# An eight-core transformer kernel: the first group's maxima rows sent from ScalarE's queue, the statistics of X's second half computed earlier, and the turns of the maxima later

### What does this kernel compute?

```python
x = x + _L0_xattn_ref(_layernorm(x, axis=-1), ctx_1024, ...)      # x: (2, 1024, 256)
# inside, self-attention first:
q = jnp.einsum('bsd,hde->bhse', q_in, Wq)
k = jnp.einsum('btd,hde->bhte', k_in, Wk)
v = jnp.einsum('btd,hde->bhte', v_in, Wv) + bv[None, :, None, :]
scores = jnp.einsum('bhse,bhte->bhst', q, k) * scale
scores = jnp.where(mask, scores, -jnp.inf)
p = jax.nn.softmax(scores, axis=-1)
o = jnp.einsum('bhst,bhte->bhse', p, v)
```

### Which lines change?

It has four parts. The three row DMAs of each half of the first group are issued by ScalarE's queue, at the place of "neg" in its program, and no longer by SyncE's; the loads behind them in SyncE's queue stay in order. The statistics of X's second half are taken by VectorE ahead of the copies of the first half's transposes, and GpSimd copies one weight to its by-row layout between the two powers instead of both after the first. When the first group's pack is loaded, the query part no longer waits for the keys' store. The second half's turn is at unit 9 instead of 7, while the last maxima of its group stay at unit 5 (in the first group they end there instead of at unit 6), and the turn of the first half comes one maximum later.

```diff
--- before.py
+++ after.py
@@ -80,7 +80,7 @@
 
 
 
-NEG_AT, PV_LAG, OUT_AT, STEP_WEIGHT, ROW_WEIGHT, EARLY_MAXIMA = 7, 3, 3, 600, 100, 8
+LAST_MAX_AT, NEG_AT, PV_LAG, OUT_AT, STEP_WEIGHT, ROW_WEIGHT, EARLY_MAXIMA = 6, 9, 3, 3, 600, 100, 8
 EVAC_AT, HALF_OUT_AT, CONTEXT_AT, CONTEXT2_AT, NORM_AT, TURN_AT, QUERY_AT, QUERY_PARTS_AT, MASKS_AT = 18, 21, 2, 1, 28, 42, 45, 45, 1
 
 PROJ_STEPS = 8 + 1 + TPB // 2
@@ -129,12 +129,12 @@
     places = {}
     units = len(STEPS) * GRP
     steps_work = [STEP_WEIGHT + 512 * (c + 1) - max(P * tt, 512 * c) for tt, c in STEPS for _ in range(GRP)]
-    for u in range(NEG_AT):
+    for u in range(LAST_MAX_AT):
         rest = half_order(0, 1)[EARLY_MAXIMA:]
-        places[(0, u)] = rest[len(rest) * u // NEG_AT:len(rest) * (u + 1) // NEG_AT]
+        places[(0, u)] = rest[len(rest) * u // LAST_MAX_AT:len(rest) * (u + 1) // LAST_MAX_AT]
     for m in range(1, GROUPS):
         maxima = half_order(m, 0) + half_order(m, 1)
-        window = [(m - 1, u) for u in range(NEG_AT, units)] + [(m, u) for u in range(NEG_AT - 1)]
+        window = [(m - 1, u) for u in range(LAST_MAX_AT, units)] + [(m, u) for u in range(LAST_MAX_AT)]
         work = [ROW_WEIGHT + P * (st + 1) for _, _, _, st in maxima]
         done, passed = 0, 0
         total = sum(steps_work[u] for _, u in window)
@@ -143,7 +143,7 @@
             while done < len(maxima) and sum(work[:done + 1]) * total <= passed * sum(work):
                 places.setdefault((n, u), []).append(maxima[done])
                 done += 1
-                if done == len(maxima) // 2 + 2:
+                if done == len(maxima) // 2 + 3:
                     places[(n, u)].append(("neg", m, 0))
         assert done == len(maxima)
     return places
@@ -849,6 +849,13 @@
                 eng.wait_ge(plain_ready, 4 * PLAIN.index((name, i // 4)) + i % 4 + 1)
             else:
                 eng.wait_ge(ln_ready, 4 * SCALED.index((name, i // 4)) + i % 4 + 1)
+
+        def write_rows(eng, n, half):
+
+            eng.wait_ge(mparts_ready, 2 * n + half + 1)
+            for r in range(3):
+                eng.dma_start(PACKQ[n % SLOTS][ROWS + r:ROWS + r + 1, half, :, :].rearrange("o j (t s) -> o (j t) s", s=P),
+                              mparts[32 * half:32 * half + 16, n % 2, r, :]).then_inc(mrows_in[half][n % SLOTS], 16)
 
         def load_rows(eng, c):
             eng.wait_ge(xmparts_ready, c + 1)
@@ -1475,8 +1482,11 @@
                 once, twice, full = ROWS - HD, TRIPLE, [HD, 3, 512 * GRP]
                 for dst, src in ((queries[0:TRIPLE], q.rearrange("c e s -> e c s")),
                                  (queries[twice:once], q[0:2]),
-                                 (queries[once:ROWS], q[0]),
-                                 (keys[0:TRIPLE], k[0].unsqueeze(1).broadcast_to(full)),
+                                 (queries[once:ROWS], q[0])):
+                    sp.dma_start(dst, src).then_inc(pack_in[half][n % SLOTS], 16)
+                if n == 0:
+                    sp.wait_ge(parts_out[2 * half + 1], 16)
+                for dst, src in ((keys[0:TRIPLE], k[0].unsqueeze(1).broadcast_to(full)),
                                  (keys[twice:once], k[1].unsqueeze(0).broadcast_to([2, HD, 512 * GRP])),
                                  (keys[once:ROWS], k[2])):
                     sp.dma_start(dst, src).then_inc(pack_in[half][n % SLOTS], 16)
@@ -1488,8 +1498,7 @@
             for half in range(2):
                 for w in range(2):
                     store_half(w, half)
-                for w in range(2):
-                    sp.wait_ge(parts_out[2 * half + w], 16)
+                sp.wait_ge(parts_out[2 * half], 16)
                 load_half_pack(0, half)
             for w in range(2):
                 store_parts(0, w, GRP * HD)
@@ -1533,16 +1542,14 @@
                     for rows, _, part in PACK_ROWS:
                         for b in range(B):
                             sp.dma_start(YKEYS[rows, :, b, 0:T], src[part, b]).then_inc(ykeys_in, 16)
-                for half in range(2):
-                    sp.wait_ge(mparts_ready, 2 * n + half + 1)
-                    for r in range(3):
-                        sp.dma_start(PACKQ[n % SLOTS][ROWS + r:ROWS + r + 1, half, :, :].rearrange("o j (t s) -> o (j t) s", s=P),
-                                     mparts[32 * half:32 * half + 16, n % 2, r, :]).then_inc(mrows_in[half][n % SLOTS], 16)
-                    if (n, half) == (0, 0):
-                        for w in range(2):
-                            sp.wait_ge(parts_out[6 + w], 16)
-                        load_pack(2)
-                        later_loads()
+                if n == 0:
+                    for w in range(2):
+                        sp.wait_ge(parts_out[6 + w], 16)
+                    load_pack(2)
+                    later_loads()
+                else:
+                    for half in range(2):
+                        write_rows(sp, n, half)
                 if 1 <= n < GROUPS - 2:
 
                     arrived(sp, ("score", n - 1) + LAST_SCORE)
@@ -1680,6 +1687,8 @@
             for op, n, *at in attention_plan():
                 if op == "project":
                     project(0, *at)
+                elif op == "neg" and n == 0:
+                    write_rows(act, 0, at[0])
                 elif op == "score":
                     tt, c, j = at
                     key = ("score", n, tt, c, j)
@@ -1913,8 +1922,8 @@
                 v.scalar_tensor_tensor(out=lean[:, lo:hi], in0=mv[:, lo:hi, 0:1].rearrange("p i o -> p (i o)"), scalar=-1.0,
                                        in1=rstd[:, lo:hi], op0=ALU.mult, op1=ALU.mult).then_inc(lean_ready, 1)
 
-            def statistics(src, tiles):
-                for i in tiles:
+            def statistics(src, tiles, left=None):
+                for i in left or tiles:
                     ins = v.bn_stats(stats[:, i, :], src[:, i, :])
                 link(ins)
                 for i in tiles:
@@ -1946,14 +1955,19 @@
                                            op0=ALU.mult, op1=ALU.add).then_inc(ln_ready, 1)
 
             batches = [list(range(4 * k, 4 * k + 4)) for k in range(CHUNKS)] + [list(range(TILES, TILES + OWN))]
-            for k in range(CHUNKS):
-                dve.wait_ge(x_in[k], 16)
-                layernorm(X, H, batches[k])
-                if k == 0:
-                    for i in batches[0]:
-                        arrived(dve, ("t_in", i))
-                        released(v.tensor_copy(TR[:, :, P * i:P * i + P],
-                                               PS[:, uses[("t_in", i)][0], 0:D].rearrange("p (k s) -> p k s", k=KC)), ("t_in", i))
+            dve.wait_ge(x_in[0], 16)
+            statistics(X, batches[0])
+            dve.wait_ge(x_in[1], 16)
+            for i in batches[1][:3]:
+                v.bn_stats(stats[:, i, :], X[:, i, :])
+            lean_of(batches[0])
+            statistics(X, batches[1], batches[1][3:])
+            for i in batches[0]:
+                arrived(dve, ("t_in", i))
+                released(v.tensor_copy(TR[:, :, P * i:P * i + P],
+                                       PS[:, uses[("t_in", i)][0], 0:D].rearrange("p (k s) -> p k s", k=KC)), ("t_in", i))
+                if i == 1:
+                    lean_of(batches[1])
 
             loaded(dve, "bv1")
             def project(b, step):
@@ -2588,12 +2602,10 @@
             wqkv = a["wqkv"].rearrange("(k p) e f -> p k e f", p=P)
             for name, k in NORMS[:CHUNKS]:
                 power(name, k)
-                if k == 0:
-                    for w in range(2):
-                        loaded(pool, ("wq1", "wk1")[w])
-                        g.tensor_copy(BYROW[w].rearrange("p (n e h) -> p n h e", e=HD, h=GRP),
-                                      W6[:, w * KC * D:(w + 1) * KC * D].rearrange("p (n h e) -> p n h e", h=GRP, e=HD)).then_inc(by_row_ready, 1)
-                    pool.wait_ge(by_row_ready, 2)
+                loaded(pool, ("wq1", "wk1")[k])
+                g.tensor_copy(BYROW[k].rearrange("p (n e h) -> p n h e", e=HD, h=GRP),
+                              W6[:, k * KC * D:(k + 1) * KC * D].rearrange("p (n h e) -> p n h e", h=GRP, e=HD)).then_inc(by_row_ready, 1)
+                pool.wait_ge(by_row_ready, k + 1)
                 if (name, k) == ("in", CHUNKS - 1):
                     link(g.memset(VEXT[:, :, :, HD:HD + 1], 1.0))
                     link(g.memset(negm, 0.0))
```

### What does the profiler show before the change?

One profiled execution on the slowest core, in us unless ns is written; L12 is line 12 of the kernel. 1 busy time (PEld: TensorE's weight loads), 2 busy tenths in 40 slices (PEclk: granted clock), 3 DMA queues, 4 the chain that ended last, 5 costly groups with the idle time before them and its releaser, 6 DMA issues.

```text
span 609.9 us, 8701 instructions; the slowest of 8 cores (598.4 to 609.9 us)
## 1 busy us (share of the span) xinstructions
PE 531.3 (87%) x3059; PEld 312.2 (51%) x3059; DVE 358.7 (59%) x802; ACT 233.7 (38%) x514; POOL 183.7 (30%) x272
## 2 busy tenths in 40 slices
PE   7789089989897897789998999969799998998998
PEld 3336054343342233434468776544444767685798
DVE  3396066877787448424563857534457697874364
ACT  2520025656665670431761624206256013003162
POOL 4930024232322326040272531272023018208010
PEclk9788658999999899996598999979799999999888
DMA  7367530015020007280000000763403500002000
GB/s 203 90 179 206 141 104 18 1 30 153 3 41 2 1 27 131 72 167 20 1 1 1 2 1 0 250 114 93 66 3 107 171 0 1 1 1 70 0 1 18
DMA packets 31514, 37.97 MB, mean 62 GB/s; under 512 B 10458, under 2 KB 27888, under 8 KB 30832
## 3 DMA queue, kind: packets, MB, share of 16 engines
q1 hardware_dynamic: 31184, 34.28, 22.7%
q0 software_dynamic: 288, 3.15, 1.5%
HBM read 30.33 MB, written 6.79 MB: 61 GB/s over the span
## 4 chain that ended last, share of the span: by engine, by line
PE 62%; DVE 21%; issue 7%; ACT 5%; DMA 3%; SPq 1%; POOL 1%; DVEq 0%; ACTq 0%; POOLq 0%
PE PS L880 57%; DVE negm L2173 4%; DMA ARENA<-xq_parts 2%; DVE ARENA L2408 2%; ACT ARENA L1697 1%; DVE ARENA L2240 1%; DVE H L1928 1%; DVE H L1936 1%; DVE stats L1918 1%; PE PS L1070 1%; PE PS L1201 1%; DVE H L1945 1%; DMA xq_parts<-ARENA 1%; DVE TRL L2063 1%; DVE QOWN L2408 1%
## 5 line engine op out<-in xcount | busy, mean ns | idle before, releaser
L880 PE MATMUL PS<-ARENA 128*17 128x512 f32 (+13 forms) x840 | 145.2, 463 | 23.9 <-issue 15.4
L1697 ACT ACTIVATE ARENA<-PS 128x512 f32<-128x512 f32 (+3 forms) x192 | 84.0, 495 | 95.4 <-PE PS L880 93.8
L2173 DVE TENSOR_REDUCE negm<-PS 128x1 f32<-128x128 f32 (+7 forms) x128 | 89.9, 751 | 39.9 <-PE PS L880 39.1
L880 PE MATMUL PS<-identb 128*128 128x512 bf16 x365 | 90.4, 398 | 9.5 <-DVE ARENA L2081 3.0
L880 PEld LDWEIGHTS PS<-ARENA 128*17 128x17 f32 (+4 forms) x840 | 42.0, 100 | 94.2 <-issue 58.4
L2523 POOL TENSOR_SCALAR_AFFINE_SELECT ARENA<-ARENA 128x128 f32<-128x128 f32 x128 | 37.6, 299 | 144.2 <-ACT ARENA L1697 142.0
L2496 POOL TENSOR_TENSOR rstd<-var,halves 128x4 f32<-128x4 f32 (+1 forms) x17 | 18.2, 1070 | 163.4 <-DVE var L1923 92.4
L880 PEld LDWEIGHTS PS<-identb 128*128 128x128 bf16 x365 | 35.8, 101 | 56.5 <-issue 14.1
L880 PE MATMUL PS<-WQKVP,TRR 128*128 128x512 f32 x144 | 45.6, 398 | 1.1 <-DVE ARENA L2408 1.1
L880 PE MATMUL PS<-ARENA,W 77*17 77x512 f32 (+2 forms) x152 | 37.9, 493 | 3.0 <-issue 1.6
L1611 ACT ACTIVATE H<-X,lean,rstd 128x256 f32<-128x256 f32 x32 | 16.7, 592 | 58.8 <-DVE lean L1913 58.7
(11 more groups left out here) (279 smaller groups left out, 889.1 us busy)
## 6 DMA issues: line engine op xcount, KB each, us to landing
ARENA<-in_w SPq DMA_DIRECT2D x2, 2048.0 KB, 13.8
ARENA<-qk_parts SPq DMA_DIRECT2D x16, 192.0 KB
ARENA<-in_wqkv POOLq DMA_DIRECT2D x2, 1536.0 KB, 13.6
ARENA<-qk_parts SPq DMA_DIRECT2D x16, 128.0 KB
ARENA<-in_wf SPq DMA_DIRECT2D x2, 1024.0 KB, 9.8
BC<-in_bcast SPq DMA_DIRECT2D x1, 1792.0 KB, 19.7
qk_parts<-ARENA SPq DMA_DIRECT2D x2, 768.0 KB, 11.1
xq_parts<-ARENA SPq DMA_DIRECT2D x4, 384.0 KB, 4.8
```

The source lines that it names most:

```text
L880: return nc.tensor.matmul(o, lhsT, rhs, start=start, stop=stop, **kw)
L1697: ins = nc.scalar.activation(PROB[GRP * (step % 2) + j][:, 0:w], PS[:, uses[key][0], 0:w], ACT.Exp, scale=HD ** -0.5)
L2173: ins = v.tensor_reduce(negm[:, n % 2, at_column:at_column + 1], PS[:, bank:bank + 2, :].rearrange("p b s -> p (b s)")[:, 0:P * (st + 1)], ...
```

### What were the times without the change?

| | |
|---|---|
| median of 3 runs | 612.19 us |
| the profiled execution, its own time | 612.02 us |
| its span (slowest core) | 609.9 us |
| spans of the cores | 598.4 to 609.9 us |
| PE busy | 531.3 us (87%) |
| DVE busy | 358.7 us (59%) |
| ACT busy | 233.7 us (38%) |
| POOL busy | 183.7 us (30%) |

### What did the forecast say?

TensorE was taken to set the pace where the change acts, except for one hole of 14.82 us. The sum was 612.2 - 14.8 - 2.8 - 0.7 - 3.0 + 2.5 = 593.4 us, range 586 to 600 us.

### Did it help?

Change in run time: -2.7%.

The changed kernel took 595.75 us (median of 4 runs, 594.93 to 598.27) against 612.23 us: a ratio of 0.9725, 95% interval 0.9681 to 0.9769. The profiled execution's slowest core has a span of 593.9 us (before 609.9).

The account below looks back on a forecast made before the run.

Parts of the forecast that it names:

- The hole of 14.8 us ahead of the first score goes: TensorE idle before the first score: maxima rows issued from ScalarE's queue land ahead of 58 us, removing the whole wait, minus 14.8.
- The statistics moved up, minus 2.8 us: Before the projections: second half's lean, normalized tiles and transpose copies come earlier, so the 24 projection matmuls start 2.8 us earlier.
- The queries loaded without waiting for the keys' store, minus 0.7 us at most: First group's pack load: the query part no longer waits for the keys' store, minus 0.7 us at most, an estimate.
- The clock after the hole, minus 3.0 us: TensorE from 76 to 100 us, granted clock 0.61: without the hole it runs faster until VectorE sets it, minus 3.
- 2.5 us given back by ScalarE's issue and the wait for BC: ScalarE's exponentials stand behind the second half's rows and their issue, and VectorE waits for BC: plus 2.5.
- The later turns of the maxima into rows, about 0: Second half's later turn saves TensorE short waits but brings rows close to first use in the other groups: about 0.

### Why was the prediction right or wrong?

The forecast was 593.4 us (586 to 600); 595.75 us was measured. Its largest term was right, and that carried it. But that it came so near is partly luck. All terms of the forecast lie up to the end of attention and add up to 18.8 us; there the gain was 13.7 us (last exponential at 212.23 us instead of 225.97, medians of the cores). A part of the rest came from stages that the change doesn't touch.

**The hole of 14.8 us ahead of the first score goes: right in size, its mechanism only in part.** The main cause of the outcome is that the first half's three rows of maxima (4 KB each), which the first score needs, are issued at 46.6 us, 11 us ahead of the load of the broadcast vectors (BC, 1792 KB), and no longer at 55.6 us, 0.5 us behind it. They land before TensorE has ended its other work, and the first score moved from 76.16 to 61.67 us (median of the cores), 14.5 us; with the rows alone moved to ScalarE's queue it stood at 61.44 us. The forecast read the hole as the rows landing behind BC in the same queue. In the kernel before they did: the third row took 18.7 us and landed 0.4 us after BC. But the queue and the order in it are not what decides. With BC put behind the rows in that queue, the first score still stood at 71.68 us: a row issued 0.64 us ahead of BC landed 12.4 us after its issue. With the rows in ScalarE's queue and BC already in flight they took 11.8 us. With the rows early in SyncE's own queue they landed within 3.0 us, and the first score stood at 61.40 us. So while the 1792 KB of BC are under way, rows of 4 KB are slow whichever of the two queues issues them; what saves them is to be issued well ahead of it. The Trainium skill, page "DMA: Bandwidth & Descriptors", section "Issuing engines are not separate DMA queues", says that DMAs of the scalar, sync and gpsimd engines run on the same 16 DMA engines and interleave; the 11.8 us agree with that.

**What the prediction did not see: the same order would have held the second half's rows.** With the first half's rows sent early by SyncE itself, the kernel took 0.9959 of before (0.9922 to 0.9997), since SyncE reached the second half's rows only at 91.9 us, behind the third pack and the later loads, and TensorE then waited 11.67 us. In the kernel before this wall was hidden: TensorE was so late that the second half's rows were ready at 89.97 us and issued at 90.00 us. The gain needs both halves out of that order.

**The statistics moved up, minus 2.8 us: wrong.** The step took it that the second half's lean (minus the mean times the inverse spread, which the normalized tiles wait for), its tiles and ScalarE's copies of its transposes would all come earlier, and that the first half would not suffer. The lean came earlier, at 12.09 us instead of 14.83. But the statistics of the second half wait 1.67 us for their X ahead of the first half's lean in VectorE's order, so the first projections start at 13.88 us instead of 11.96 (cores with X at the same time). ScalarE's copies stand behind the casts of these projections and start at 21.16 us instead of 19.53, and the 24 projection matmuls at 22.95 us instead of 21.72. With the statistics put back in the changed kernel the first score stood at 60.43 us against 61.67: nothing was won there.

**The queries loaded without waiting for the keys' store, minus 0.7 us at most: not seen.** No run has it alone. With the rows alone moved the first score stood at 61.44 us, with all four parts of the change at 61.67 us; so the statistics and this load, 3.5 us in the forecast, brought nothing together.

**The clock after the hole, minus 3.0 us, and 2.5 us given back by ScalarE's issue and the wait for BC: their net near, neither seen by itself.** The granted clock did rise, from 0.61 to 0.86 between 76 and 100 us. VectorE's wait for BC was 0.88 us, ScalarE issued the second half's rows in 1.80 us, and the wait of TensorE for ScalarE right behind that issue was 0.69 us. The net of both was put at -0.5 us. From the first score to group 1's first exponential it went from 46.61 us to 45.54 us with the rows alone moved, and to 44.76 us with the old turns kept in the changed kernel: -1.1 to -1.9 us. By the last exponential of attention this is gone again (150.13 us before, 151.09 and 150.98 us in these two, 150.27 us in the changed kernel). How much of it is the clock, and so whether 3.0 us was the right size for it, stays open; the waits that can be seen are below the 2.5 us.

**The later turns of the maxima into rows, about 0: right as far as the runs can tell, but only one of its two reasons was seen.** With the turns of both halves and the places of the maxima put back as before, the way from the first score to the last exponential took 150.98 us, in the changed kernel 150.27 us, and single cores differ by more. That the later turn brings the rows close to their first use came true: TensorE waits for them three more times, 0.6 to 1.3 us each, which it never does with the turns undone. Short waits saved elsewhere were not shown.

**Not foreseen: 5 us in the last stage.** The slowest core of before took 58.77 us from its last expert projection to the end at a granted clock of 0.84, that of after 53.73 us at 1.00. In the profiled executions of all the other kernels, all eight cores took 53.7 us, so this is no effect of the change. Cores 4 to 7 of before would have ended near 604.9 us without it, and core 1 at 606.7 us would have been the slowest instead of 609.9 us: an estimate from the spans of that execution, by which some 3 of the 16 us between the two profiled executions are not the change's. Whether the other timed executions of before had it too was not measured.

### What carries over to other kernels?

When a small DMA is late, read two times apart: when its queue issued it, and how long it took to land. Here the rows were ready at 45.4 us and stood for 10 us in an in-order queue behind waits and bulk loads. That alone would have cost nothing, by an estimate: issued by 57 us and landing in 2 to 3 us, they would have been in place before TensorE ran out of work at 61 us. But it put them beside a large transfer, and there the last of them took 18.7 us. Before counting a removed wait as won, look for the next item in the same queue that the earlier schedule will ask for sooner. Work put ahead of another in an in-order engine brings its own wait with it. And when two schedules are compared by a mark in the trace, take a mark that the change doesn't itself move: here the second half's turn in group 1 stands two score units later in the changed kernel. From the first score to it, the changed kernel took 53.68 us and the one with the turns undone 51.61 us, yet to group 1's first exponential they took 45.43 and 44.76 us.

### What did the runs show of the hardware?

DMAs of 4 KB took 2.0 to 3.0 us to land when SyncE issued them while BC (1792 KB) was not in flight (the second half's rows of the kernel before, and the first half's rows sent early in its queue). Beside BC's load the third of three took 12.4 to 14.0 us when issued some 0.6 us ahead of it in the same queue, 10.1 to 13.3 us from another queue, and 17.4 to 18.9 us when issued about 2 us behind it in the same queue. The first two of three issued ahead of it landed in 2.1 to 2.3 us. The Trainium skill, page "DMA: Bandwidth & Descriptors", section "Queues, rings and completion order", says that a DMA engine changes between its queues packet by packet; no run here shows the packets' order.

The granted clock of the last stage was 0.84 on cores 4 to 7 and 1.00 on cores 0 to 3 in one execution of the kernel before, and cost the slower four 5.0 us of 58.8. In the seven other profiled executions, each of another kernel, this stage took 53.7 us on every core.
